# Opening loads and gathers reordered, and two moves at the end of each step, in a one-layer language model tower

## What was changed

The loads of W_q, W_k and W_v get semaphores of their own, and all later loads are issued once the rows of the first sequence are there. The first sequence's rows are taken tile by tile, with the splits of W_q and W_k placed between them. The second gather follows the first at once, with indices of its own. The padding of vz is cleared later, the second sequence's rows get their bias behind the first normalisation, and its statistics and normalisation move forward. In every step attnT of the last tile goes ahead of the ranks on VectorE, and on ScalarE the copy of q's second half goes behind that of awT.

```diff
@@ -68,6 +68,16 @@
     return isinstance(seq.number, int) and seq.number == 0
 
 
+def is_second(seq):
+
+    return isinstance(seq.number, int) and seq.number == 1
+
+
+def is_third(seq):
+
+    return isinstance(seq.number, int) and seq.number == 2
+
+
...
@@ -298,9 +312,7 @@
 
         out_t = out.rearrange("(s t p) d -> s p t d", s=SEQS, t=T)
 
-        loads = [(wvb_raw, w_vb.rearrange("(k p) m -> p k m", p=P)), (causal[:], causal_in),
-                 (headmask[:], headmask_in), (quadmask[:], quadmask_in), (halves[:], halves_in),
-                 (bbeta[:], bb.partition_broadcast(P)),
+        loads = [(bbeta[:], bb.partition_broadcast(P)), (causal[:], causal_in), (quadmask[:], quadmask_in),
                  (wo[:], w_o.rearrange("(k p) m -> p k m", p=P)),
                  (wff_raw[:], w_ff.rearrange("(k p) m -> p k m", p=P)), (wb[:], w_b),
                  (brouter[:], router_b.partition_broadcast(P)),
...
@@ -313,8 +325,13 @@
                 sp.dma_start(idx_all[:], tokens).then_inc(idx_loaded, 16)
                 sp.dma_start(bias_tok[:], tok_bias.partition_broadcast(P)).then_inc(bias_loaded, 16)
                 sp.dma_start(ident[:], ident_in).then_inc(ident_loaded, 16)
-                for i, w in enumerate((w_q, w_k)):
-                    sp.dma_start(w_raw[:, i], w.rearrange("(k p) m -> p k m", p=P)).then_inc(qk_loaded, 16)
+                sp.dma_start(w_raw[:, 0], w_q.rearrange("(k p) m -> p k m", p=P)).then_inc(wq_loaded, 16)
+                sp.dma_start(w_raw[:, 1], w_k.rearrange("(k p) m -> p k m", p=P)).then_inc(wk_loaded, 16)
+                sp.dma_start(wvb_raw, w_vb.rearrange("(k p) m -> p k m", p=P)).then_inc(wvb_loaded, 16)
+                for t in range(T):
+                    sp.wait_ge(first_rows[t], 16)
+                sp.dma_start(headmask[:], headmask_in).then_inc(norm_loaded, 16)
+                sp.dma_start(halves[:], halves_in).then_inc(norm_loaded, 16)
                 for dst, src in loads:
                     sp.dma_start(dst, src).then_inc(loaded, 16)
 
...
@@ -336,25 +353,28 @@
             def _(pool):
                 def gather(n):
 
-                    wait_for(pool, gathered, n.at(16 * T, 0))
+                    if is_third(n):
+                        for t in range(T):
+                            pool.wait_ge(first_rows[t], 16)
+                    wait_for(pool, gathered, n.at(16 * T, -2 * 16 * T))
                     wait_for(pool, h_ready, n.at(T, -T))
-                    nc.gpsimd.tensor_copy(idx[:], idx_all[:, bass.ds(n.number * T, T)]).then_inc(idx_copied, 1)
+                    nc.gpsimd.tensor_copy(idx[n.parity][:], idx_all[:, bass.ds(n.number * T, T)]) \
+                        .then_inc(idx_copied, 1)
                     pool.wait_ge(idx_copied, n.at(1, 1))
                     stand(pool, pool_stood)
                     for t in range(T):
+                        landed = first_rows[t] if is_first(n) else gathered
                         nc.gpsimd.indirect_dma_start(
                             out=rows[n.parity][:, t, :], out_offset=None, in_=table,
-                            in_offset=bass.IndirectOffsetOnAxis(ap=idx[:, t:t + 1], axis=0),
-                        ).then_inc(gathered, 16)
+                            in_offset=bass.IndirectOffsetOnAxis(ap=idx[n.parity][:, t:t + 1], axis=0),
+                        ).then_inc(landed, 16)
 
                 pool.wait_ge(idx_loaded, 16)
                 gather(Seq(0, 0))
+                gather(Seq(0, 1))
                 nc.gpsimd.memset(gate[:], 1.0)
                 nc.gpsimd.memset(aw[:], 1.0).then_inc(pool_set, 1)
                 pool.wait_ge(pool_set, 1)
-                nc.gpsimd.memset(vz[0][:], 0.0)
-                nc.gpsimd.memset(vz[1][:], 0.0).then_inc(pad_set, 1)
-                pool.wait_ge(pad_set, 1)
 
                 def halve_q(a, m):
 
...
@@ -384,7 +404,9 @@
 
                 def add_bias(n):
 
-                    pool.wait_ge(gathered, n.at(16 * T, 16 * T))
+                    if is_second(n):
+                        pool.wait_ge(bias_loaded, 16)
+                    pool.wait_ge(gathered, n.at(16 * T, 0))
                     for t in range(T):
                         nc.gpsimd.tensor_tensor(rows[n.parity][:, t, :], rows[n.parity][:, t, :], bias_tok[:],
                                                 ALU.add).then_inc(rows_ready, 1)
...
@@ -401,20 +423,25 @@
                             .then_inc(vz_ready, 1)
 
                 def run(n, a, b, c):
-                    if n and not is_first(n):
+                    if n and not is_first(n) and not is_second(n):
                         gather(n)
                     if a:
                         square_low(a, 0)
                         square_low(a, 1)
-                    if n and not is_first(n):
+                    if n and not is_first(n) and not is_second(n):
                         add_bias(n)
                     if a:
                         if is_first(a):
-                            pool.wait_ge(loaded, LOADED)
+                            pool.wait_ge(norm_loaded, 16 * 2)
                         halve_q(a, 0)
                         halve_q(a, 1)
                     if n:
                         norm_1(n)
+                    if n and is_first(n):
+                        add_bias(Seq(0, 1))
+                        nc.gpsimd.memset(vz[0][:], 0.0)
+                        nc.gpsimd.memset(vz[1][:], 0.0).then_inc(pad_set, 1)
+                        pool.wait_ge(pad_set, 1)
                     if a:
                         scale_v(a)
 
...
@@ -457,11 +484,13 @@
                     nc.scalar.activation(ksq[:, t, :], src[:, 0:D], ACT.Square)
                     out_of(a, f"t{t}", ktok[:, t, :], src[:, 0:D])
 
-                def take_q(a, m):
+                def square_q(a, m):
                     src = ready(a, f"q{m}")
                     wait_for(act, attn_ready, a.at(T, -T))
                     nc.scalar.activation(rq[a.parity][:, m, :], src[:], ACT.Square).then_inc(qsq_ready, 1)
-                    out_of(a, f"q{m}", qT[a.parity][:, m, :], src[:])
+
+                def copy_q(a, m):
+                    out_of(a, f"q{m}", qT[a.parity][:, m, :], ready(a, f"q{m}")[:])
 
                 def square_high(a, m):
 
...
@@ -555,6 +584,9 @@
                     if a:
                         for t in range(T):
                             take_k(a, t)
+                    if n and not b:
+                        rstd_1(n)
+                        norm_1(n)
                     if c:
                         take_y(c, 1)
                     if a:
@@ -563,7 +595,7 @@
                         take_v(a, 0)
                         take_v(a, 1)
                         take_v(a, 2)
-                    if n:
+                    if n and b:
                         rstd_1(n)
                         norm_1(n)
                     if a:
...
@@ -578,10 +610,13 @@
                     if c:
                         exp_logits(c)
                     if n:
-                        take_q(n, 0)
-                        take_q(n, 1)
+                        square_q(n, 0)
+                        copy_q(n, 0)
+                        square_q(n, 1)
                     if c:
                         take_aw(c)
+                    if n:
+                        copy_q(n, 1)
                     if b:
                         rstd_2(b)
                     if n:
...
@@ -596,8 +631,9 @@
                 nc.vector.memset(eps_ln[:], EPS_LN).then_inc(vec_set, 1)
                 dve.wait_ge(vec_set, 1)
 
-                dve.wait_ge(qk_loaded, 16 * 2)
-                for i, w in enumerate((wq, wk)):
+                def split_w(w, i, w_loaded):
+
+                    dve.wait_ge(w_loaded, 16)
                     nc.vector.tensor_copy(w[0][:], w_raw[:, i]).then_inc(w_high_ready, 1)
                     dve.wait_ge(w_high_ready, i + 1)
                     nc.vector.tensor_tensor(w[1][:], w_raw[:, i], w[0][:], ALU.subtract).then_inc(w_split, 1)
...
@@ -763,14 +799,17 @@
                 def stats_1(n):
 
                     rows_ = rows[n.parity]
-                    if is_first(n):
-
-                        dve.wait_ge(bias_loaded, 16)
-                        dve.wait_ge(gathered, 16 * T)
-                        for t in range(T):
+                    for t in range(T):
+                        if is_first(n):
+
+                            if t == 0:
+                                dve.wait_ge(bias_loaded, 16)
+                                split_w(wq, 0, wq_loaded)
+                            if t == 2:
+                                split_w(wk, 1, wk_loaded)
+                            dve.wait_ge(first_rows[t], 16)
                             nc.vector.tensor_tensor(rows_[:, t, :], rows_[:, t, :], bias_tok[:],
                                                     ALU.add).then_inc(rows_ready, 1)
-                    for t in range(T):
```

(29 more changed lines are left out.)

## The computation

```python
h = jnp.take(weight.T, tokens, axis=0) + bias
x = layernorm(h)
q, k, v = x @ Wq, x @ Wk, x @ Wv              # 16 heads
beta = sigmoid(x @ Wb + bb)
q, k = l2norm(q), l2norm(k)                   # per head
scores = einsum('blhd,bthd->bhlt', q, k) * beta * tril
h = h + einsum('bhlt,bthe->blhe', scores, v) @ Wo
y = layernorm(h)
gate = softmax(y @ router_W.T + router_b)     # the top 2 of 6, renormalised
h = h + y @ base_W.T + base_b + shared(y) + sum(gate_e * routed_e(y))
```

## Baseline

| | |
|---|---|
| time, median of 3 runs | 632.58 us (631.44 to 632.91) |
| profiled execution: time, span | 629.3 us, 627.3 us |
| TensorE matmul busy | 567.0 us (90%) |
| VectorE busy | 491.8 us (78%) |
| ScalarE busy | 314.4 us (50%) |
| GpSimd busy | 256.2 us (41%) |
| chain that ended last, by engine | PE 65%, DVE 24%, issue 6% |

### Profiler output for the unedited kernel

How to read it: one execution, slowest core, us unless ns; L and a number is a source line. 1 busy time by engine, 2 the same in 40 slices (tenths; PEclk the granted TensorE clock), 3 DMA queues, 4 the chain that set the end, 5 groups by cost and what they waited for, 6 DMA issues and landing times.

```text
span 627.3 us, 16492 instructions
## 1 busy us (share of the span) xinstructions
PE 567.0 (90%) x5888; PEld 452.1 (72%) x5888; DVE 491.8 (78%) x1214; ACT 314.4 (50%) x753; POOL 256.2 (41%) x340
## 2 busy tenths in 40 slices
PE   0678999999999999999999999999999999996765
PEld 0556768787877878787877878787877878784654
DVE  2256789797979889797979889797979889777653
ACT  0474564655555554655555564655555564632020
POOL 4468263617254453717254452707254452301000
PEclk9989999999999999999999999999999999999987
DMA  5101010202020010202020010202010010101010
GB/s 159 36 1 36 2 36 1 69 2 68 2 68 0 24 43 0 67 0 67 0 63 4 20 47 0 67 0 67 0 57 10 17 50 0 34 2 34 2 34 33
DMA packets 14509, 19.16 MB, mean 31 GB/s; under 512 B 2337, under 2 KB 12434, under 8 KB 14482
## 3 DMA queue, kind: packets, MB, share of 16 engines
q1 hardware_dynamic: 11410, 10.40, 5.0%
q0 software_dynamic: 3072, 8.39, 4.6%
HBM read 10.39 MB, written 8.39 MB: 30 GB/s over the span
## 4 chain that ended last, share of the span: by engine, by line
PE 65%; DVE 24%; issue 6%; ACT 2%; DMA 1%; POOL 1%; DVEq 0%; POOLq 0%; ACTq 0%
PE score L947 11%; DVE probs L609 9%; PE front L900 8%; PE attn L1001 8%; PE attn L990 8%; PE front L914 7%; PE score L1035 6%; PE score L1042 5%; PE attn L984 3%; DVE above L672 2%; PE attn L961 2%; DVE above L682 2%; DVE kn L720 2%; PE front L934 1%; PE cps L1021 1%
## 5 line engine op out<-in xcount | busy, mean ns | idle before, releaser
L609 DVE TENSOR_TENSOR probs<-score,causal 128x512 f32<-128x512 f32 x256 | 159.0, 684 | 31.0 <-PE score L947 28.7
L400 POOL TENSOR_TENSOR vz<-vraw,vscale 128x256 f32<-128x256 f32 x64 | 44.8, 730 | 102.7 <-DVE vscale L736 99.1
L1001 PE MATMUL attn<-wo,attnT 128*128 128x256 f32 x256 | 70.9, 399 | 7.1 <-DVE attnT L620 7.1
L345 POOL DMA_INDIRECT rows<-table_in,idx x64 | 62.5, 977 | 27.8 <-issue 14.6
L382 POOL TENSOR_SCALAR xn<-rows,rstd,nmr 128x256 f32<-128x256 f32 x32 | 17.4, 549 | 138.1 <-DVE nmr L760 138.1
L990 PE MATMUL attn<-probs,vz 128*32 128x128 f32 x2048 | 69.2, 275 | 5.1 <-DVE state L627 4.7
L947 PE MATMUL score<-qeo,kT 32*128 32x256 f32 x1024 | 73.3, 400 | 0.0
L990 PEld LDWEIGHTS attn<-probs,vz 128*32 128x32 f32 x2048 | 52.5, 109 | 16.7 <-issue 16.7
L1001 PEld LDWEIGHTS attn<-wo,attnT 128*128 128x128 f32 x256 | 43.4, 189 | 28.1 <-DVE attnT L620 13.8
L372 POOL TENSOR_TENSOR qsq_low<-rq,qsq_high 128x512 fp32r<-128x512 f32 x32 | 40.4, 1284 | 39.7 <-ACT qsq_high L469 39.6
L947 PEld LDWEIGHTS score<-qeo,kT 32*128 32x128 f32 x1024 | 46.2, 184 | 12.0 <-issue 9.5
(11 more groups left out here) (109 smaller groups left out, 1307.8 us busy)
## 6 DMA issues: line engine op xcount, KB each, us to landing
result<-h SPq DMA_DIRECT2D x15, 512.0 KB, 2.9
rows<-table_in,idx POOLq DMA_INDIRECT x64
result<-h SPq DMA_DIRECT2D x4, 128.0 KB, 1.7
wff_raw<-w_ff_in SPq DMA_DIRECT2D x1, 374.0 KB
vraw<-w_vb_in SPq DMA_DIRECT2D x1, 272.0 KB
ksq<-w_q_in SPq DMA_DIRECT2D x1, 256.0 KB, 3.5
ksq<-w_k_in SPq DMA_DIRECT2D x1, 256.0 KB, 3.8
wo<-w_o_in SPq DMA_DIRECT2D x1, 256.0 KB
```

Of the source, the lines that this page charges most:

```text
L345: nc.gpsimd.indirect_dma_start(out=rows[n.parity][:, t, :], out_offset=None, in_=table, in_offset=bass.IndirectOffsetOnAxis(ap=idx[:, t:t ...
L400: nc.gpsimd.tensor_tensor(v_heads(vz[a.parity], t, 0, PAIRS), v3, s3, ALU.mult) \
L609: nc.vector.tensor_tensor(probs[t % 2][:, g].rearrange("p m e l -> p (m e) l"), score[:, g].rearrange("p m e l -> p (m e) l"), causal[:].u ...
L1001: mm = nc.tensor.matmul(tok, attnT[t % 2][:, m, :], wo[:, m, :], start=(m == 0), stop=(m == KH - 1))
```

## A guess before measuring

TensorE was taken as the limit in the middle of the run (567.0 of 627.3 us busy). The sum was 632.6 - 2.9 - 1.2 - 4.5 = 624.0 us, with 619.5 to 628.0 in 8 of 10 cases.

## Measured

The edit saved 1.2% of the run time.

| | before | after |
|---|---|---|
| time, median | 632.75 us (4 runs) | 624.73 us (622.39 to 627.03, 4 runs) |
| ratio to before | | 0.9875, 95% interval 0.984 to 0.9909 |
| profiled execution: time, span | 629.3, 627.3 us | 622.39, 620.3 us |
| TensorE matmul busy | 567.0 us | 565.8 us |
| chain, by engine | PE 65%, DVE 24% | PE 80%, DVE 12% |

What follows compares the result with a forecast made beforehand.

Steps and rivals of the forecast that it cites:

- The steps' mechanism: End of each step: attnT computed first lets the projection start earlier, about 0.3 us in each of 15 steps, 4.5 us.
- awT's move saves nothing by itself: End of each step: awT ahead of q's copy keeps the rank matmuls fed at the earlier time, saving nothing alone.
- The first half of the opening: Opening: the first normalisation on GpSimd stops waiting for the statistics, GpSimd itself becoming its limit; 2.9 us saved.
- The second half of the opening: Opening: the second normalisation no longer stands behind the bias add and second gather; about 1.2 us more saved.
- the very way in which the prediction said the time could end slower: Steps: late last heads idle VectorE, gates' weights miss TensorE's turn by some 0.4 us a step; 634.6 us; slower 0.04.

## Review

### Why the time came out as predicted, though three of its terms did not

**Main cause: attnT ahead of the ranks.** attnT holds the last tile's heads, which TensorE loads as weights for the projection by Wo; VectorE used to rank the experts before it computed it. With that move alone a step took 34.85 us instead of 35.35, 0.50 of the 0.59 us that a step gained in all. It is the largest part of the gain. Over whole times it is less sharp: the medians, 630.67 us against 633.36, differ by 2.7 us, and the ratio, 0.9922 (0.9866 to 0.9978), stands for about 5. The mean offsets in ten settled steps show where it comes from, in us from the first matmul of q's first half (q0; q1 is the second half; the k-v products open the next step):

| | attnT done | projection starts | q1 starts | awT's matmuls start | next k-v products | step |
|---|---|---|---|---|---|---|
| before | 1.85 | 1.91 | 2.69 | 6.09 | 8.01 | 35.35 |
| attnT ahead, alone | 0.58 | 1.49 | 2.17 | 5.57 | 7.50 | 34.85 |
| awT ahead, alone | 1.84 | 1.90 | 2.68 | 6.08 | 7.90 | 35.25 |
| whole change | 0.59 | 1.50 | 2.17 | 5.59 | 7.41 | 34.76 |

**The steps' mechanism was right, their size too small.** The prediction took 0.3 us a step, 4.5 us in all, from the stretch between q0's handing over and the projection's start; 0.59 us a step was measured, and 7.86 us over the fifteen steps. The projection starts 0.42 us earlier. It is also 0.10 us shorter (0.78 to 0.68 us until q1), since its first weight load no longer starts only with the matmuls. The Trainium skill has the rule for that (TensorE: Matmul & The Clock Gate, "Architectural detail: the array is 16× 32×32, not 1× 128×128"): TensorE's queue can pull a weight load ahead of matmuls in flight. The trace agrees: with attnT early its load starts 0.22 us ahead of its matmuls, at 358.46 against 358.68. The idle time that the row of the projection shows before the change (0.20 us in one step, 0.29 in another) was less than the stretch that could be won. On such rows the Trainium skill (Perfetto Trace Analysis, "Tensor Engine Instruction (MATMUL, LD_WEIGHTS)") says that a matmul's end is estimated from its size and not observed; 0.42 us from start to start against 0.20 to 0.29 of idle time fits that.

**That awT's move saves nothing by itself was wrong, by a little.** awT, the transposed gates' weights, is copied out ahead of q's second half. Alone this move shortened a step by 0.10 us: the start of its matmuls stayed (6.08 against 6.09), but they went over to the next k-v products 0.11 us sooner. The wait of their weight load for awT shrank from 6.3 us in 16 waits before to 2.8 in 3 in the changed kernel. Over the whole kernel the effect was too small for the runs (ratio 0.9972, 0.9935 to 1.0009).

**The first half of the opening was right.** 2.9 us was predicted for the first normalisation, 3.10 measured (18.34 to 15.24). The last of the first sequence's four tiles got its bias at 11.08 us; before, even the first got it only at 13.96. All four had landed by 10.38 us, when SyncE issued the first of the loads held back behind them; whether holding these back brought that about was not tested apart. GpSimd, with its four further gathers and memsets, became the limit as forecast: VectorE's factor nmr was ready at 13.15, two microseconds before it.

**The second half of the opening failed.** The prediction added 1.2 us, because the second normalisation no longer stood behind the gather and the bias. TensorE's wait for it did go, but another came in its place, and the k-v products came only 1.56 us earlier. The step that failed is the assumption that a normalisation moved ahead is off the path of v. In the changed kernel ScalarE takes it ahead of the norms of q and the copies of v, and waits 1.98 us for nmr, which VectorE computes only behind the clamps of q's norms. TensorE then waits 2.38 us for the bank of its third v tile. With ScalarE's old order put back in a kernel that had only the opening, that wait fell from 2.65 to 0.62 us, and a wait of 1.23 us for the second normalisation came back. So the move won next to nothing even where the clock stayed full: from VectorE's first clamp to the k-v products it took 13.28 us with the opening alone (31.50 to 44.78) and 13.40 before (34.22 to 47.62), 0.12 us where 1.2 had been added. In the changed kernel's profiled execution the same stretch took 15.04 us (31.02 to 46.06), 1.64 lost. There the granted clock, as a share of TensorE's full speed, stood at 0.50 from the end of the wait for v (36.46) to the second transposes (39.35); in the run with the opening alone, whose wait was as long, it stayed at 1.00. The kernel before had a slow stretch of its own, 0.77 from 33.36 to 40.77, so none of these differences is free of the clock. Whether the wait makes a fall of the clock more likely is open.

**The end of the run was left out of the sum.** There, too, the ranks go behind attnT, but no q or k of a later sequence is left for TensorE to do meanwhile. From the start of the last feed-forward matmul beside attention to the transposes of the gates' weights it took 4.46 or 4.47 us in all four traces with the ranks first (before, awT's move alone, the opening with either order on ScalarE), and 5.13 and 5.14 us in the two with attnT first: 0.67 us lost. The timeline of the kernel before there:

```profile
598.34 0.41 DVE L620 SCALAR_TENSOR_TENSOR attnT<-attn,rq 128x256 f32<-128x256 f32 x1
...
600.49 0.66 PE L1021 MATMUL cps<-ident,aw 128*113 128x128 f32 x4 [0.55 <-DVE aw L712]
```

And of the changed kernel:

```profile
589.62 0.42 DVE L656 SCALAR_TENSOR_TENSOR attnT<-attn,rq 128x256 f32<-128x256 f32 x1 [0.57 <-PE attn L1032]
...
590.44 0.45 DVE L723 TENSOR_REDUCE rank<-above 128x24 f32<-128x288 f32 x1
...
591.99 0.62 DVE L748 TENSOR_TENSOR aw<-score,gate 128x448 f32<-128x448 f32 x1
...
592.76 1.12 PE L1065 MATMUL cps<-ident,aw 128*113 128x128 f32 x4 [1.53 <-DVE aw L748]
...
594.57 3.78 PE L1086 MATMUL score<-wb,awT 113*128 113x256 f32 x8 [0.69 <-ACT awT L513]
```

VectorE idles 0.57 us for the heads, where the ranks stood before, and TensorE's wait for the gates' weights grows from 0.55 to 1.53 us. This is the very way in which the prediction said the time could end slower; it came true in this last step. In the loop attnT started right behind its heads and the transposes of the gates' weights did not wait. Most of the other 1.7 us that the end lost in the profiled execution is the clock: awT's matmuls took 3.78 us here at a granted 0.50, and 1.99 before. With attnT alone ahead they took 2.00 us behind the same 5.13, so the later ranks do not bring the slow clock by themselves.

**The sum.** Predicted: 4.1 us from the opening, 4.5 from the steps, nothing at the end. In the two profiled executions: 1.56, 7.86, and 2.42 lost. That the median came within 0.8 us of the prediction was luck: the steps' surplus made up for the opening and the end. The three parts run alone multiply to 0.9922 x 0.9972 x 0.9977 = 0.9871, against 0.9875 for the whole change, though each factor has an interval of 0.4 to 0.6% to either side. The opening alone (0.9977, 0.9931 to 1.0023) isn't clear of zero.

### What to carry to other kernels

When an operand that TensorE loads as weights comes late, count from the start of the matmul before to the start of the matmuls that use it, with the weight load: the idle time in the row is less than what can be won. When work is moved ahead on an in-order engine, look at what it waits for there and at what stands behind it; a wait that cost nothing at the old place can hold back the path at the new one. And read a reordering separately for the first and the last pass of a pipeline, where the work that hid the moved instruction is missing.

### What the runs showed that was not expected

The settled steps repeat in pairs to a few hundredths of a microsecond within each trace; what else differs between the traces lies at the ends. The second step that has k-v products took 35.75 to 36.41 us in three traces (before, the whole change, the opening with ScalarE's old order) and 40.03 to 40.94 in the other three. Where it was long, VectorE's first addition of states (L632, both operands in SBUF) took 4.4 to 4.6 us; over the kernel before it took 0.29 to 1.73. The timeline of the run with attnT alone ahead:

```profile
83.85 2.52 POOL L372 TENSOR_TENSOR qsq_low<-rq,qsq_high 128x512 fp32r<-128x512 f32 x2
...
84.82 5.25 DVE L632 TENSOR_TENSOR state<-state 128x128 f32<-128x128 f32 x2
...
86.32 2.76 POOL L389 TENSOR_TENSOR rows<-rows,bias_tok 128x256 f32<-128x256 f32 x4
...
89.07 2.89 POOL L364 TENSOR_SCALAR qeo<-qT,halves 128x512 f32<-128x512 f32 x4
...
91.06 0.80 PE L1001 MATMUL attn<-wo,attnT 128*128 128x256 f32 x1 [3.38 <-DVE attnT L620]
```

The same stretch of the kernel before:

```profile
81.86 2.51 POOL L372 TENSOR_TENSOR qsq_low<-rq,qsq_high 128x512 fp32r<-128x512 f32 x2
...
82.86 2.46 DVE L632 TENSOR_TENSOR state<-state 128x128 f32<-128x128 f32 x2
84.33 2.93 POOL L389 TENSOR_TENSOR rows<-rows,bias_tok 128x256 f32<-128x256 f32 x4
```

Before, the first addition is through at 84.59 (82.86 + 1.73), just behind GpSimd's qsq_low, which ends near 84.37. With attnT alone ahead it is through only at 89.38 (84.82 + 4.56), just behind the bias additions as well. The Trainium skill (SBUF — State Buffer, "SBUF: two separate sides") has a rule that fits: VectorE's instructions with two SBUF inputs and GpSimd's that read SBUF hold a shared port pair exclusively, and the other engine waits for the whole instruction. The traces agree, with the 1.73 and the 4.56 us. Why the addition gets in behind qsq_low in one execution and only behind the bias additions in another is open. A kernel without the bias additions on GpSimd, which would test it directly, was not tried.

The clock follows. In the three traces with the long step it fell within that step, in the other three it stayed at 1.00 there. In the run with attnT alone ahead TensorE waited 3.38 us for attnT, after a stretch of 2 us with no matmul at all, and the granted clock then fell from the full 2.4 GHz to the half, 1.2 GHz:

```profile
87.80:89.80 2.00, 0.00 (x0) 0.00 (x0) 1.97 (x2) 0.91 (x4) 2.00 (x3) 1.00 0.00 0
89.80:91.80 2.00, 0.74 (x2) 0.65 (x3) 2.00 (x5) 0.00 (x0) 2.00 (x4) 0.57 0.00 0
91.80:93.80 2.00, 2.00 (x7) 1.54 (x6) 1.97 (x5) 0.00 (x0) 0.16 (x1) 0.50 0.00 0
```

Over the 31 runs of the kernel before, those with a mean granted clock of 0.983 or more took 628.70 to 633.13 us, those with 0.975 or less 635.89 to 639.41. A spread as large as the effect of the change is why terms of half a microsecond were read from settled steps and not from whole times.
